# The last query tile of a causal attention, split over two column halves of TensorE

**Profiler page.** How to read it: one execution, slowest core, us unless ns; L and a number is a source line. 1 busy time by engine, 2 the same in 40 slices (tenths; PEclk the granted TensorE clock), 3 DMA queues, 4 the chain that set the end, 5 groups by cost and what they waited for, 6 DMA issues and landing times. The chain is left out here.

```text
span 2895.9 us, 53454 instructions
## 1 busy us (share of the span) xinstructions
PE 2702.8 (93%) x19102; PEld 2123.3 (73%) x19102; DVE 1887.0 (65%) x7235; ACT 1785.9 (62%) x4118; POOL 1758.3 (61%) x1831
## 2 busy tenths in 40 slices
PE   5688999999999999999999999999999998899787
PEld 3466787778777887778777787778777787777664
DVE  3466675767577775866677775866677766765425
ACT  3455666666675666666676666666676666665430
POOL 5777775776577755776577755776577756750000
PEclk8899999999999999999999999999999999999889
DMA  6455334633255324633255323643255323432199
GB/s 187 119 148 139 112 114 120 169 110 103 86 158 140 109 86 118 164 117 98 88 156 141 113 84 118 155 124 97 85 158 152 116 84 95 126 82 95 28 397 394
DMA packets 218212, 382.59 MB, mean 132 GB/s; under 512 B 43849, under 2 KB 128777, under 8 KB 217051
## 3 DMA queue, kind: packets, MB, share of 16 engines
q0 software_dynamic: 88992, 250.76, 30.0%
q1 hardware_dynamic: 126363, 113.95, 13.1%
q10 hardware_dynamic: 2592, 14.45, 1.2%
HBM read 316.90 MB, written 62.13 MB: 131 GB/s over the span
## 5 line engine op out<-in xcount | busy, mean ns | idle before, releaser
L532 POOL DMA_INDIRECT shared<-pair_table,idx x1800 | 1737.8, 965 | 836.4 <-issue 527.7
L1144 PEld LDWEIGHTS bank_o<-vals,prob_t 128*128 128x128 f32 x5200 | 634.4, 192 | 130.3 <-ACT prob_t L579 65.3
L1144 PE MATMUL bank_o<-vals,prob_t 128*128 128x128 f32 x5200 | 663.2, 277 | 31.5 <-ACT prob_t L579 31.5
L579 ACT ACTIVATE prob_t<-bank_r 128x512 f32<-128x512 f32 (+3 forms) x728 | 383.3, 548 | 479.8 <-PE bank_r L1131 479.0
L834 DVE CUSTOM_DVE_ANT_0 prob<-bank_r,mask 128x512 f32<-128x512 f32 (+3 forms) x728 | 449.9, 628 | 310.4 <-PE bank_r L1122 308.0
L1122 PE MATMUL bank_r<-keys,qt 128*128 128x512 f32 (+3 forms) x1456 | 640.7, 556 | 0.0
L824 DVE SCALAR_TENSOR_TENSOR shared<-shared,wb 128x128 f32<-128x128 f32 x1800 | 516.6, 347 | 160.4 <-ACT shared L560 159.7
L560 ACT ACTIVATE shared<-shared,wa 128x128 f32<-128x128 f32 x1800 | 561.6, 392 | 42.7 <-DMA shared<-pair_table,idx 42.6
L1111 PEld LDWEIGHTS bank_r<-convw_t,smp_t 128*128 128x128 f32 x3600 | 444.2, 194 | 56.8 <-issue 36.3
L1111 PE MATMUL bank_r<-convw_t,smp_t 128*128 128x128 f32 x3600 | 477.5, 279 | 1.5 <-ACT smp_t L565 1.5
L1131 PE MATMUL bank_r<-ident,prob 128*128 128x128 f32 x2600 | 382.2, 274 | 13.8 <-ACT prob L657 13.8
(11 more groups left out here) (168 smaller groups left out, 2235.7 us busy)
## 6 DMA issues: line engine op xcount, KB each, us to landing
shared<-in_dram SPq DMA_DIRECT2D x32, 1024.0 KB, 17.9
shared<-pair_table,idx POOLq DMA_INDIRECT x1800
pair_table<-rows_out SPq DMA_DIRECT2D x112, 256.0 KB
t<-in_dram SPq DMA_DIRECT2D x48, 256.0 KB, 3.9
t_dram<-t SPq DMA_DIRECT2D x48, 256.0 KB
shared<-in_dram SPq DMA_DIRECT2D x7, 1568.0 KB
stage<-t_dram POOLq DMA_DIRECT2D x8, 832.0 KB, 7.5
pm_dram<-logit SPq DMA_DIRECT2D x8, 800.0 KB
```

Of the source, the lines that this page charges most:

```text
L532: pool.indirect_dma_start(g[t % RING][:, n, :], None, pair_table[b % 2], bass.IndirectOffsetOnAxis(ap=idx[:, b % 2, i * TAPS + n:i * TAPS ...
L579: act.activation(prob_t[q % 3][:, 0:w], ring_bank(("prob", t, c))[:, 0:w], ACT.Copy)\
L1144: last = pe.matmul(attn_ps, prob_t[q % 3][:, n * P:(n + 1) * P], vals[:, slot(tb, at), :], start=(at == 0), stop=(at == ti))
```

**Starting point.**

| | before |
|---|---|
| time, median of 3 runs | 2899.86 us (2896.79 to 2900.3) |
| span of the profiled execution | 2895.9 us (the page gives this execution no other time; the three timed runs took 2896.79, 2899.86 and 2900.3 us) |
| TensorE matmul busy | 2702.8 us (93%) |
| TensorE weight load busy (beside the matmuls) | 2123.3 us (73%) |
| VectorE busy | 1887.0 us (65%) |
| ScalarE busy | 1785.9 us (62%) |
| GpSimd busy | 1758.3 us (61%) |
| granted TensorE clock, 40 slices | 0.8 in the first two slices and two near the end, 0.9 or more otherwise |

**Task.**

```python
q = jnp.einsum('btc,hc->bth', x, Wq)
k = jnp.einsum('btc,hc->bth', x, Wk)
v = jnp.einsum('btc,hc->bth', x, Wv)
scores = jnp.einsum('bth,bsh->bts', q, k) * Cd ** (-0.5)
causal = jnp.tril(jnp.ones((Td, Td), dtype=bool))
scores = jnp.where(causal, scores, -jnp.inf)
attn = jax.nn.softmax(scores, axis=-1)
out = jnp.einsum('bts,bsh->bth', attn, v)
```

**Modification.** The last tile has 25 tiles of keys. Its 64 real queries are now put on two column halves: output rows 0 to 63 take keys of tiles 0 to 11, rows 64 to 127 the same queries with keys of tiles 12 to 23, and tile 24 with the causal mask; key tile 24 is masked away in the first half. So the tile has 13 tiles of columns in four chunks. The negated row maximum of each half (`half_max`) is swapped across the halves by a matmul with a permutation (`swap_rows`), and a minimum gives the common one. The exponential's row sum goes into a column beside the partial outputs (`both`), and two matmuls (identity and permutation) add up the halves one step later. The buffer `prob` becomes 6144 columns wide instead of 6272, and the swap and the merge each take a place in the ring.

```diff
+def split(t):
+    return t % TILES == TILES - 1
+def width_of(t):
+    return (HALF_KEYS + 1 if split(t) else t % TILES + 1) * P
 def chunks_of(i):
-    total = (i + 1) * P
+    total = width_of(i)
...
# ScalarE
+                    sums = both[:, P:P + 1] if split(v) else total[r][:, 0:1]
+                    act.activation(row, row, ACT.Exp, bias=nmax[r][:, 0:1], accum_out=sums)\
...
# VectorE
+                if 0 <= t < ALL and split(t):
+                    after(attended, t + 1)
+                    dve.tensor_copy(both[:, 0:P], attn_ps).then_inc(halved, 1)
                 for c in range(min(chunks_in(ts), 3)):
                     keep_scores(ts, c)
+                if 0 <= t < ALL and split(t):
+                    whole = ring_bank(("merge", t, 0))
+                    after(merged, t // TILES + 1)
+                    link(dve.reciprocal(inv_total[:], whole[:, P:P + 1]))
+                    add_attention(t, whole[:, 0:P])
...
+                    found, done = (half_max, half_done) if split(ts) else (nmax[ts % 2], max_done)
+                    dve.tensor_reduce(found[:, 0:1], cmax[ts % 2][:, 0:chunks_in(ts)], AXX, ALU.max,
+                                      negate=True).then_inc(done, 1)
                 for p in pieces:
                     add_second(step + 1, p)
+                if 0 <= ts < ALL and split(ts):
+                    after(swapped, ts // TILES + 1)
+                    dve.tensor_tensor(nmax[ts % 2][:, 0:1], ring_bank(("swap", ts, 0))[:, 0:1], half_max[:], ALU.min)\
+                       .then_inc(max_done, 1)
...
# TensorE
+                    if split(ts):
+                        for h in range(2):
+                            first = k0 + h * HALF_KEYS * P if k0 < HALF_KEYS * P else (TILES - 1) * P
+                            last = pe.matmul(bank[h * ROWS_HALF:(h + 1) * ROWS_HALF, 0:w], qt[k % 2][:, at:at + ROWS_HALF],
+                                             key_chunk(tb, first, w), start=True, stop=True)
...
+                def swap_halves():
+                    use = ("swap", ts, 0)
+                    after(half_done, ts // TILES + 1)
+                    free_ring(use)
+                    pe.matmul(ring_bank(use)[:, 0:1], swap_rows[:], half_max[:], start=True, stop=True).then_inc(swapped, 1)
+
+                def merge_halves(t):
+                    use = ("merge", t, 0)
+                    after(halved, t // TILES + 1)
+                    free_ring(use)
+                    pe.matmul(ring_bank(use)[:, 0:P + 1], ident[:], both, start=True, stop=False)
+                    pe.matmul(ring_bank(use)[:, 0:P + 1], swap_rows[:], both, start=False, stop=True).then_inc(merged, 1)
...
+                        for h in range(2) if at < HALF_KEYS else (1,):
+                            r, key = h * ROWS_HALF, at + h * HALF_KEYS
+                            last = pe.matmul(bank_o[r:r + ROWS_HALF, 0:P], prob_t[q % 3][:, n * P + r:n * P + r + ROWS_HALF],
+                                             vals[:, slot(tb, key), :], start=(at == 0), stop=(at == HALF_KEYS - 1 + h))
...
                 for c in range(min(chunks_in(ts), 3)):
                     scores(c)
+                if 0 <= step - LAG_T < ALL and split(step - LAG_T):
+                    merge_halves(step - LAG_T)
...
+                if 0 <= ts < ALL and split(ts):
+                    swap_halves()
                 if rounds.stop - 1 < chunks_in(v):
                     attend(rounds.stop - 1)
```

More of the change, by code:

```diff
@@ L20 @@
 LAST = N - (TILES - 1) * P
+HALF_KEYS = TILES // 2
+ROWS_HALF = P // 2
 ALL = B * TILES
@@ L55 @@
 MIDDLE = 12 * P
+PROB_COLS = 48 * P
 END = ALL + 16
@@ L169, in ring_order @@
         order += [("score", ts, c) for c in range(min(chunks_in(ts), 3))]
+        order += [("merge", step - LAG_T, 0)] if 0 <= step - LAG_T < ALL and split(step - LAG_T) else []
         order += misc_at(step, "E")
@@ L179, in ring_order @@
             order += misc_at(step, "M") if c == 1 else []
+        order += [("swap", ts, 0)] if 0 <= ts < ALL and split(ts) else []
         order += misc_at(step, "L")
@@ L235, in hybrid_kernel @@
 def hybrid_kernel(nc, x_cm, x_tok, off_w, off_b, conv_w, wq, wk, wv, gate_w, gate_b, w1, w2,
-                  c_base, c_ident, c_mask, c_group, c_sel, c_place, out):
+                  c_base, c_ident, c_mask, c_group, c_sel, c_swap, c_place, out):
     pair_table = [nc.dram_tensor(f"pair_table{r}", (PLANE, C), F32, kind="Internal").ap() for r in range(2)]
@@ L251, in hybrid_kernel @@
         first_part(nc, x_cm, x_tok, off_w, off_b, conv_w, wq, wk, wv, gate_w, gate_b, w1, w2, base, b1_t, b2, pooled, ident, shared, w_in,
-                   c_base, c_ident, c_mask, c_group, c_sel, pair_table, t2_dram, pm_dram, rz_dram)
+                   c_base, c_ident, c_mask, c_group, c_sel, c_swap, pair_table, t2_dram, pm_dram, rz_dram)
         second_part(nc, w1, w2, b1_t, b2, pooled, ident, shared, w_in, t2_dram, pm_dram, rz_dram, c_place, out)
@@ L274, in first_part @@
 def first_part(nc, x_cm, x_tok, off_w, off_b, conv_w, wq, wk, wv, gate_w, gate_b, w1, w2, base, b1_t, b2, pooled, ident, shared, w_in,
-               c_base, c_ident, c_mask, c_group, c_sel, pair_table, t2_dram, pm_dram, rz_dram):
+               c_base, c_ident, c_mask, c_group, c_sel, c_swap, pair_table, t2_dram, pm_dram, rz_dram):
     with ExitStack() as ctx:
@@ L284, in sem @@
             return ctx.enter_context(nc.semaphore(name))
-        mask = sb("mask", [P, CHUNK + P])
+        mask = sb("mask", [P, CHUNK + P + ROWS_HALF])
+        swap_rows = sb("swap_rows", [P, P])
         group = sb("group", [P, P])
@@ L320, in first_part @@
         qt = [sb(f"qt{r}", [P, CHUNK]) for r in range(2)]
-        prob = sb("prob", [P, 2 * NP - P])
+        prob = sb("prob", [P, PROB_COLS])
         cmax = [sb(f"cmax{r}", [P, 8]) for r in range(2)]
@@ L325, in first_part @@
         inv_total = sb("inv_total", [P, 1])
+        half_max = sb("half_max", [P, 1])
         prob_t = [sb(f"prob_t{r}", [P, CHUNK]) for r in range(3)]
@@ L338, in first_part @@
         rest = middle[0:E, :]
+        both = prob[:, 2 * MIDDLE:2 * MIDDLE + P + 1]
         pm_tok = middle[:, 0:TILES * E].rearrange("p (t e) -> p t e", e=E)
@@ L377, in first_part @@
         dve_link = sem("dve_link")
+        half_done, swapped, halved, merged = sem("half_done"), sem("swapped"), sem("halved"), sem("merged")
         def filled(after, use):
@@ L387, in prob_at @@
         def prob_at(t, k0, w):
-            start = 0 if t % 2 == 0 else 2 * NP - P - (t % TILES + 1) * P
+            start = 0 if t % 2 == 0 else PROB_COLS - width_of(t)
             return prob[:, start + k0:start + k0 + w]
@@ L425, in _ @@
                              (vals[:, 0, :], wq), (vals[:, 1, :], wk), (vals[:, 2, :], wv),
-                             (vals[0:E, 3, :], gate_w), (mask[:], c_mask),
+                             (vals[0:E, 3, :], gate_w), (mask[:], c_mask), (swap_rows[:], c_swap),
                              (gate_bias[:], gate_b.rearrange("(e a) -> e a", a=1))):
@@ L655, in _ @@
                     after(t2_done, v - 1)
-                    row = prob_at(v, 0, (v % TILES + 1) * P)
-                    act.activation(row, row, ACT.Exp, bias=nmax[r][:, 0:1], accum_out=total[r][:, 0:1])\
+                    row = prob_at(v, 0, width_of(v))
+                    sums = both[:, P:P + 1] if split(v) else total[r][:, 0:1]
+                    act.activation(row, row, ACT.Exp, bias=nmax[r][:, 0:1], accum_out=sums)\
                        .then_inc(exp_done, 1)
@@ L764, in index_cells @@
                 emptied(after, ("turn", k, 0 if tiles == EARLY_TILES else 3))
-                after(weights_in, 16 * 10)
+                after(weights_in, 16 * 11)
                 link(dve.tensor_tensor(pos, pos, base[:, tiles, :], ALU.add))
@@ L832, in keep_scores @@
                 after(scored, q + 1)
-                m = mask[:, CHUNK + P - w:] if c == chunks_in(t) - 1 else mask[:, 0:w]
+                m = mask[:, 0:w]
+                if c == chunks_in(t) - 1:
+                    m = mask[:, CHUNK + ROWS_HALF:] if split(t) else mask[:, CHUNK + P - w:CHUNK + P]
                 dve.tensor_tensor_reduce(prob_at(t, k0, w), ring_bank(("score", t, c))[:, 0:w], m, 1.0, NEG, ALU.add, ALU.max,
@@ L854, in keep_misc, with add_attention @@
                 last.then_inc(misc_ev_d, 1)
+            def add_attention(t, given):
+                tb, i = image_of(t)
+                k, j = GPI * tb + i // PER, i % PER
+                after(t2_out[k % 2], 16 * (k // 2))
+                dve.scalar_tensor_tensor(t2[k % 2][:, j, :], given, inv_total[:, 0:1], t1[:, t1_slot(t), :],
+                                         ALU.mult, ALU.add).then_inc(t2_done, 1)
+                after(t2_done, t + 1)
+                link(dve.bn_stats(bn_b[:], t2[k % 2][:, j, :]))
+                dve.bn_aggr(mv_b[:, k % 2 * PER + j, :], bn_b[:]).then_inc(stats_b, 1)
             after(zeroed, 4)
@@ L871, in _ @@
```

(50 more changed lines are left out.)

**Forecast.** The prediction took TensorE to bound the kernel: 8.2 us an image removed, less 0.5, 1.2 and about 1.1 us added, leaves about 5.4 us, 43 us for 8 images. It forecast 2857 us, between 2842 and 2877 us.

**Effect.** New time over old: 0.9845, so faster.

The changed kernel takes 2856.03 us, the median of 4 runs (2850.32 to 2856.67), against 2899.03 us before (4 runs, 2896.79 to 2900.3). The ratio is 0.9845, with a 95% interval of 0.9831 to 0.9859: it is faster by 43 us. The profiled span falls from 2895.9 to 2854.2 us.

A forecast was written before the change was run, and what follows sets the result against it.

The forecast's parts named there:

- The work taken out: Score chunks, rounds of turning and attending, and waiting for the exponential at the last tile: together 8.2 us an image removed.
- what was added: Merge 0.5 us, swap with a wait for VectorE 1.2 us, imperfectly overlapping pairs about 1.1 us, for each image.
- Half of the score work gone: Last tile's scores: three of six chunks of 512 removed, half of 5.8 us, so 2.9 us an image.
- Three of six rounds of turning and attending gone: Last tile, turning probabilities and attending: three rounds, one every 1.33 us, removed, saving 4.0 us an image.
- the wait for the exponential: Before the last tile's probabilities are turned: exponential shrinks from 2.98 to 1.67 us, the wait by 1.3 us.
- the forecast's premise that ScalarE and VectorE have slack in these steps: Steps around the last tile: ScalarE, VectorE and the gathers have slack while TensorE is the bound; no size given.
- the forecast that the saving is not lost: Where GpSimd stands with full buffers: the saving moves the following gathers forward too and should not be lost.
- The merge: Adding up the last tile's halves: four passes over 129 columns at about 0.13 us each, 0.5 us added.
- The swap with its wait: Last tile's maxima exchanged, with a wait for VectorE, delayed by two or three pieces of samples: estimated 1.2 us added.
- Pairs that overlap imperfectly: Half-width pairs, above all in attending with 128 moving columns and twice as many weight loads: about 1.1 us added.
- 5.4 us for each of eight images: Saving left per image after the added work is set against the removed work: about 5.4 us, 43 us for 8 images.
- The other side: Last tile's halves run one after the other, so score and attending savings are gone: some 2904 us; no separate chance.

**Why the prediction was right.**

The forecast was 2857 us, within 2842 to 2877; the kernel took 2856.03 us against 2899.03. The main cause is the one forecast: TensorE bounds the steps around the last tile, and the two column halves run side by side. With both halves put on one column half, the number and sizes of all matmuls kept, the time is 2896.19 us, so 40 of the 43 us go with the overlap. By the steps around the last tile it is 4.45 of the 4.74 us an image, 36 us for eight images; the rest of the 40 is of the size of the clock's share, which is told below. The total fits more closely than its terms do. The work taken out was put at 8.2 us an image and is worth 6.66 us, by a kernel that leaves 12 of the last tile's 25 key tiles out and adds nothing; what was added was put at 2.8 us and costs 1.92 us. That the clock, which no term of the sum held, made up most of what these terms left open in the profiles is luck.

- **Half of the score work gone, 2.9 us an image.** Mis-sized a little. Three chunks are worth 2.57 us: the kernel without 12 of the 25 key tiles shortens the score step from 21.75 to 19.18 us. The busy time from which 2.9 was taken counts the tail of each group, which the next group covers. The Trainium skill, page "TensorEngine Tiling (Array Packing)", section "Key Properties", states that different tiles of the array can execute weight loads and matmuls in parallel. By that rule the traces agree: twelve half-width score instructions take 2.80 us on two column halves and 5.36 us on one.
- **Three of six rounds of turning and attending gone, 4.0 us, and 1.3 us of the wait for the exponential.** The wait fell as said, from 1.79 to 0.51 us. The step fell by 4.19 us, from 16.95 to 12.76, not by 5.3, and the next one, which holds the merge, grew by 0.68 us. A new wait took 0.9 us: the step is so short that the next tile's samples are late, and their nine transposes spread over 1.92 us instead of 0.98. They wait for VectorE, which waits for ScalarE's scaling of the same samples (2.9 us for nine). So the forecast's premise that ScalarE and VectorE have slack in these steps held before the change and no longer after it. With 12 key tiles left out and nothing added the step is hardly shorter, 12.63 us, with 1.2 us lost in this way. So the forecast that the saving is not lost held for the gathers further on, but not for the samples next in line. The imperfect overlap that was feared in attending is small: 16 half-width instructions take 1.09 us where 8 full-width ones took 1.06.
- **The merge, 0.5 us.** Right: its two matmuls start 0.22 us apart, and 0.32 us pass from the second to the next group.
- **The swap with its wait, 1.2 us, a figure worked out from no row.** Too dear. Without the exchange the score step is shorter by 0.65 us and the time 2850.27 us. TensorE waits for VectorE's maximum for 0.16 us only.
- **Pairs that overlap imperfectly, above all in attending, 1.1 us, likewise from no row.** Near in sum and wrong in kind. In the score step 0.69 us remain over full width once the exchange is out, against about 0.15 us in attending (3.14 against 2.99 us from the start of its last groups to the next). Of the 0.69 us some 0.4 us are changes between full and half width at 0.1 us each, 0.3 us slower pairs. The same page of the Trainium skill, "TensorEngine Tiling (Array Packing)", states in the same section that changing the tiling mode drains TensorE; the trace agrees, with 0.1 us a change.
- **5.4 us for each of eight images.** Too much by 0.7 us. Step by step, six images gained 4.7 us each and the seventh 5.9. That makes 34 us, and with 2.4 us at the last tile of the last image and behind it about 37, where 43 were forecast.
- **The clock was not in the forecast.** In the profile of before, TensorE's granted clock falls to 0.50, that is 1.2 GHz instead of 2.4, in one step of six images, behind 1.6 us of waiting for samples, and each dip costs 1.7 us: six score instructions take 4.44 us in place of 2.74. In the profile of the changed kernel, whose images are shorter, the same waits are followed by a dip in one image. This is 8.5 us of the 41.7 between the spans, of which 3.3 us are given back in the first and the last image. The steps concerned have the same work and the same waits in both kernels, so nothing shows this as a merit of the split. With the waits filled by idle matmuls those dips go, but four others come behind other waits, and the time of the kernel before is 2896.61 us, about as it was. How much of the 43 us between the medians is clock stays open. The four runs of the changed kernel had a mean granted clock of 0.979, and 26 later runs of the kernel before 0.9765; among those 26, a clock lower by 0.001 goes with a time longer by about 1.2 us, which gives an estimate of 3 us.
- **The saving is not lost to the gathers.** Right: behind the three steps each step of the middle images is as long as before to 0.1 us, apart from the one with the dip.

The other side, the halves one after the other, was put at about 2904 us; the kernel that does this takes 2896.19. That was somewhat too dear: an image gains 0.3 us (48.07 to 47.78 us over the three steps), where a small loss was put.

**What to carry to other kernels.**

A tile with half its rows empty can take two sets of keys at once on two column halves, if TensorE bounds the step. Here its streaming halves, and the price is 1.9 us an image for the exchange, the sum and the changes of width, against 6.7 us removed. Count the cost of a step by the starts of its groups and not by their busy time, and ask what the shortened step will wait for next. Before a difference of some microseconds is put down to an edit, compare step by step: here steps that the edit doesn't touch carried 8.5 of the 41.7 us through the clock, and 3.3 us went the other way.

**What the runs showed of the hardware.**

Changing between matmuls of 128 output columns of TensorE and of 64 costs about 0.1 us each way, even where both halves go to the same columns: in the kernel with both halves on one column half too 1.08 us pass between the samples' nine transposes (1417.43 us) and the first half-width scores (1418.51 us), and 0.98 us where full-width scores follow them.

The clock dips to 1.2 GHz in the middle of a kernel whose TensorE is 93% busy, behind waits of 0.3 to 2.1 us each, and the same waits have a dip in one image (1233.50 us of the changed kernel, six instructions in 4.44 us) and none in the one before it (912.34 us, 2.74 us). The Trainium skill, page "TensorE: Matmul & The Clock Gate", section "What's actually happening", says that the monitor behind the clock runs free of the kernel's own start, so that a change of speed depends on where the work lands; the dips that moved in the filled kernel agree with it, though no run here shifted a wait in time and changed nothing else.

Apart from these dips, a step repeats within 0.1 us over the second to the sixth image, and most steps within 0.02 us.
